# Stacking the parts of q and k in transfers of eight heads instead of four

## The chip, the cores and the metric

The kernel runs on one core of one Trainium2 chip. The metric is the device time of one execution in microseconds (us). Three runs of the kernel before gave 1882.24, 1886.31 and 1887.44 us; their median is 1886.31 us.

## The reference

The input is 8 sequences of 512 tokens with 256 features in float32. Two layers follow each other, each added to its own input:

- a delta-rule layer (16 heads of 16 features): projections, a short convolution over 4 tokens, a state that is updated token by token, a gated output, `x1 = x + delta(layernorm(x))`;
- a block on `y = layernorm(x1)`: causal softmax attention with 16 heads of 16 features, then a mixture of 8 experts, top 2, with its own residuals.

The change lies in the attention of the second layer: per batch (one sequence) and head, `softmax(q k^T / 4)` over 512 x 512 scores with a causal mask, in float32 accuracy.

## The kernel before

**Stages.** The program runs the stages `delta`, `attend`, `route`, `experts`, `combine` one after another. `attend` (L1325) takes about 500 us of the span, from 741 us to about 1253 us; only it changes.

**The attention's work.** Scores are made on TensorE (PE) in bfloat16, with full accuracy by splitting. Each projected q and k value (L1832) is cut in three bfloat16 parts, high, middle and low (ScalarE L1750 and L1752, GpSimd L1563, VectorE L1634 and L1639). The three parts of 128 features x 512 tokens go to a DRAM buffer `parts` in one transfer (`parts`, L1439, 384 KB, four a batch). From there they are gathered into a stack: for each head a column block whose 96 partitions are six pairings of the parts (`PARTS_Q`, `PARTS_K`, L1340), so that one matmul with 96 rows sums six partial products. There are two stacks, one for even and one for odd batches (`stack`, L1370; in the profile `x` for the even, whose memory lies in the later x1, and `attend_stack` for the odd ones).

**Filling a stack.** `stack_up(b, g)` (L1442) fills the four heads of group g of batch b: it waits until all four `parts` transfers of the batch have landed, and, from batch 2 on, until the key scores of batch b - 2 have read those heads (L1446). Then it issues 12 transfers (q and k, six row blocks each, L1449), each of 16 partitions x 4 heads x 1 KB = 64 KB. Four groups make 48 transfers a batch. Each transfer adds 16 to the semaphore `stacked[g]`, and `query_scores` of a head of this group waits for all 12 (L1850).

**The slots.** Every engine walks the same list of slots, 16 to a batch, one per head (L1518, L1597, L1721, L1798, L1936). In slot s PE computes `query_scores` of head s (L1846, 8 matmuls), whose block maxima VectorE reduces (`head_max`, L1647), then `key_scores` of the head that came 20 slots earlier (L1865), for ScalarE's exponential (L1774), and between them the side work named in `ATTEND_PE`: projections, value products, outputs and the mixing product. A query score waits for the head_max of the head before (L1852), for both use the same three banks from batch 1 on.

**The order of SP.** All transfers of `attend` are issued by SyncE (SP), in the order of `ATTEND_SP` (L1299). An entry (kind, index, offset) at a slot stands for batch slot // 16 + offset; the slots only order the entries, and what SP does next depends on the waits at their heads. Since SP's offsets run two batches ahead of PE's, one batch in SP's order is: `sums` 2 and 3 (`pack`, L1461: four transfers of 32 KB that gather the attention output, L1468, and one of 8 KB with the sums, L1470), `parts` 1 to 3 of the batch after next, the sums by row (L1475), their inverses back to DRAM after VectorE's reciprocal (`shares`, L1480, wait on L1677), the next rows (`rows`, L1433, 512 KB), the inverses spread over the features (`spread`, L1488, two transfers of 256 KB whose source is repeated 16 times), stack group 0, `sums` 0, stack groups 1 and 2, `maxima` (L1458), `sums` 1, `parts` 0, and after `sums` 2 and `parts` 1 of the next round stack group 3. Query scores of head 0 of the batch follow soon after group 0.

In what follows, b0 to b7 are the batches and h0 to h15 the heads of a batch in the query scores.

Of the kernel before, what the change touches and what calls it, by code (L numbers as in the profile page):

```python
# [14 lines left out]
HEADS, HEAD = 16, 16  # L15
# [272 lines left out]
def delta(nc, ps, ident, minus_half, x, Wq, Wk, Wv, Wg, Wb, conv_wq, conv_wk, conv_wv, norm_w, Wo, x1_dram):  # L288
# [1009 lines left out]
}  # L1298
ATTEND_SP = {  # L1299
    (4, 0): [("sums", 2, 0)],  # L1300
    (5, 0): [("parts", 1, 3), ("stack", 3, 2), ("sums", 3, 0)],
    (7, 0): [("parts", 2, 3), ("parts", 3, 3), ("by_row", 0, 0), ("shares", 0, 0)],
    (8, 0): [("rows", 0, 5)],
    (9, 0): [("spread", 0, 0)],
    (10, 0): [("stack", 0, 3), ("sums", 0, 1)],
    (12, 0): [("stack", 1, 3)],
    (13, 0): [("stack", 2, 3)],
    (14, 0): [("maxima", 0, 2), ("sums", 1, 1)],
    (15, 0): [("parts", 0, 4)],
}  # L1310
# [14 lines left out]
def attend(nc, ps, ident, minus_half, x1_dram, x1, y2, fWqT, fWkT, fWvT, fWoT, w_ln1):  # L1325
    QUAD = 4
    QUADS = HEADS // QUAD
# [9 lines left out]
    SIDE = (6, 7)  # L1337
    SCALES = 7
    AO_DMAS = 16 * (QUAD + 1)
    PARTS_Q, PARTS_K = (0, 0, 1, 1, 0, 2), (0, 1, 0, 1, 2, 0)  # L1340
    sems = []
    with ExitStack() as ctx:
        def sb(name, shape, dt=F32):
            return ctx.enter_context(nc.sbuf_tensor("attend_" + name, shape, dt))

        def sem(name):
            sems.append(nc.alloc_semaphore(name="attend_" + name))
            return sems[-1]
# [16 lines left out]
        sums = sb("sums", [P, HEADS * SEQ // P])  # L1365
# [4 lines left out]
        stack = [[stack0[:, 0], stack0[:, 1]], [stack1[:, 0], stack1[:, 1]]]  # L1370
# [7 lines left out]
        parts_dram = nc.dram_tensor("parts", (2, 3, BATCH, DIM, SEQ), BF16, kind="Internal").ap()  # L1378
# [8 lines left out]
        side_full, ynT_ready, hi_ready, full_ready = (sem("side_full"), sem("ynT_ready"), sem("hi_ready"),  # L1387
                                                      sem("full_ready"))
        rest_done, mid_done, lo_done, parts_out = sem("rest_done"), sem("mid_done"), sem("lo_done"), sem("parts_out")
        stacked = [sem(f"stacked{g}") for g in range(QUADS)]  # L1390
        v_ready, v_copied = sem("v_ready"), sem("v_copied")
        by_query, maxed, neg_ready, max_split = sem("by_query"), sem("maxed"), sem("neg_ready"), sem("max_split")
        max_out, max_stacked = sem("max_out"), sem("max_stacked")
        by_key, exp_done, selected, ao_ready = sem("by_key"), sem("exp_done"), sem("selected"), sem("ao_ready")
# [8 lines left out]
        def bank(kind, b, i):  # L1403
            return ps[:, SIDE[USE[kind, b, i] % 2], :]
# [10 lines left out]
        def query_banks(a):  # L1415

            return 3 * (a % 2) if a < HEADS else 0
# [8 lines left out]
        with nc.Block() as block:  # L1426
            @block.sync
            def _(sp):
# [10 lines left out]
                    sp.dma_start(parts_dram[w, :, b, g * P:(g + 1) * P, :].rearrange("a p t -> p a t"), part[:, n])\  # L1439
                        .then_inc(parts_out, 16)  # L1440

                def stack_up(b, g):  # L1442

                    sp.wait_ge(parts_out, 64 * (b + 1))
                    if b >= 2:
                        sp.wait_ge(by_key, HEADS * (b - 2) + QUAD * (g + 1))  # L1446
                    for w, of in enumerate((PARTS_Q, PARTS_K)):
                        for r, p in enumerate(of):
                            sp.dma_start(stack[b % 2][w][r * HEAD:(r + 1) * HEAD, g * QUAD:(g + 1) * QUAD, :],  # L1449
                                         parts_dram[w, p, b, g * QUAD * HEAD:(g + 1) * QUAD * HEAD]  # L1450
                                         .rearrange("(h d) t -> d h t", d=HEAD)).then_inc(stacked[g], 16)

                def maxima(b):
                    sp.wait_ge(max_out, b + 1)
# [17 lines left out]
                def sums_by_row(b):  # L1472
                    for g in range(QUADS):
                        sp.wait_ge(ao_out[g], AO_DMAS * (b + 1))
                    sp.dma_start(sums[:], sums_dram[b].rearrange("h (s t) -> (h s) t", s=P // HEADS))\  # L1475
# [15 lines left out]
                def prep(units, now):  # L1491
                    for kind, i, off in units:
                        b = now + off
                        if not 0 <= b < BATCH:
                            continue
                        if kind == "rows":
                            rows(b)
                        elif kind == "parts":
                            parts(b, i)
                        elif kind == "stack":  # L1500
                            stack_up(b, i)
                        elif kind == "maxima":
                            maxima(b)
                        elif kind == "sums":
                            pack(b, i)
                        elif kind == "by_row":
                            sums_by_row(b)
                        elif kind == "shares":
                            shares_to_dram(b)
                        elif kind == "spread":  # L1510
                            shares_spread(b)
# [92 lines left out]
            def _(dve):  # L1604
# [74 lines left out]
                def share(b, k):  # L1679
                    dve.wait_ge(spread, 16 * KT * (b + 1))  # L1680
                    for g in (2 * k, 2 * k + 1):
                        dve.wait_ge(ao_out[g], AO_DMAS * (b + 1))
                    to = packed[:, b % 2, k, :]
# [44 lines left out]
            def _(act):  # L1728
# [47 lines left out]
                def weighted(b, g):  # L1776
                    act.wait_ge(side_full, full_at("outputs", b, g))
                    if b:
                        act.wait_ge(ao_out[g], AO_DMAS * b)
                    nc.scalar.copy(ao[:, g, :], bank("outputs", b, g)).then_inc(ao_ready, 1)  # L1780
# [24 lines left out]
            def _(pe):  # L1805
# [40 lines left out]
                def query_scores(a):  # L1846

                    b, h = a // HEADS, a % HEADS
                    q, k_ = stack[b % 2]
                    pe.wait_ge(stacked[h // QUAD], 16 * 12 * (b + 1))  # L1850
                    if a >= HEADS:
                        pe.wait_ge(maxed, a)  # L1852
                    elif a >= 2:
                        pe.wait_ge(maxed, a - 1)
                    at = 0
                    for qt in QUERY_TILES:
                        col, n = at % 512, (qt + 1) * P
                        to = ps[:, query_banks(a) + at // 512, :]
                        nc.tensor.matmul(to[:, col:col + n], q[0:KSTACK, h, qt * P:(qt + 1) * P], k_[0:KSTACK, h, 0:n],  # L1859
                                         start=True, stop=False)  # L1860
                        m = nc.tensor.matmul(to[:, col + n - P:col + n], identb[:], mask_q[:], start=False, stop=True)  # L1861
                        at += n
                    m.then_inc(by_query, 1)
# [72 lines left out]
                for s in range(FIRST_SLOT, LAST_SLOT):  # L1936
                    prep(ATTEND_PE.get((s % HEADS, 0), ()), s // HEADS)
                    if 0 <= s < UNITS:
                        query_scores(s)
                    if LAG <= s < UNITS + LAG:  # L1940
                        key_scores(s - LAG)
                    prep(ATTEND_PE.get((s % HEADS, 2), ()), s // HEADS)
# [515 lines left out]
```

## Time and profile before

| What | us |
|---|---|
| Median of 3 runs (1882.24 to 1887.44) | 1886.31 |
| Profiled execution, own time | 1888.74 |
| Its span, first to last instruction | 1887.0 |
| PE busy over the span | 1509.7 (80%) |
| VectorE (DVE) busy | 1086.5 (58%) |
| ScalarE (ACT) busy | 763.0 (40%) |
| GpSimd (POOL) busy | 615.0 (33%) |
| Mean granted clock of TensorE | 0.878 |
| Stack transfers (L1449) in the trace | 384, 64 KB each |

Transfers by size and median time from issue to landing, as the page lists them: `parts` 384 KB, 2.7 us; the stacks 64 KB, 2.2 us; the rows `attend_x_b` 512 KB, 4.5 us; `attend_packed` 32 KB.

The span's busy shares are averages over five stages; the change touches one, so its own windows and its own waits are to be read. The timeline of SP shows when a transfer is issued and for how long SP is held by issuing it; the time to landing counts from the issue until the semaphore has its full count. In PE's timeline the bracket behind a row is the time that the engine stood idle before it, and what ended it. The granted clock is 1.00 at 2.4 GHz and 0.50 at 1.2 GHz.

### The profile page before, as it was taken

To read this page: it belongs to the slowest core of one execution; us is meant where nothing else is said; L and a number is where in the kernel's file an instruction comes from. 1 tells how busy PE (TensorE), PEld (TensorE's weight loads), DVE (VectorE), ACT (ScalarE), POOL (GpSimd) and SP (SyncE) were. 2 spreads that over 40 slices of the span, in tenths; PEclk is the share of its full clock that TensorE was granted. 3 is DMA by queue.
4 is the path that set the end of the run, shared out by engine and by line. 5 is a ranking of instruction groups with operands and counts; after the bars stand their busy time and mean duration, and the time that the engine had idled before them with its cause. 6 is when DMAs were issued, how large, how long until landed. Compare 5 with 4: busy or idle time off the path is not lost. (4 is left out here: it accounts for less than half of the span.)

```text
span 1887.0 us, 34585 instructions
## 1 busy us (share of the span) xinstructions
PE 1509.7 (80%) x12314; PEld 978.4 (52%) x12315; DVE 1086.5 (58%) x1835; ACT 763.0 (40%) x1412; POOL 615.0 (33%) x763
## 2 busy tenths in 40 slices
PE   4649878988888994778999988837689999999910
PEld 2436655656566673344555554426656666666600
DVE  3957996898699763586777764225922222222233
ACT  3436544645554551225555544613023333333300
POOL 2612722352253235324434332325021111111066
PEclk9759999988998997789999998965589999999965
DMA  3010002000200001353444432173211111111145
GB/s 56 1 23 7 13 12 41 13 12 20 34 13 13 19 25 51 105 164 100 119 127 134 119 114 63 32 245 133 86 45 44 44 45 47 47 44 44 31 124 152
DMA packets 112460, 120.91 MB, mean 64 GB/s; under 512 B 17980, under 2 KB 99656, under 8 KB 112328
## 3 DMA queue, kind: packets, MB, share of 16 engines
q1 hardware_dynamic: 100304, 96.01, 17.4%
q0 software_dynamic: 6528, 17.83, 3.5%
q10 hardware_dynamic: 5496, 5.27, 0.9%
q8 instruction: 88, 1.44, 0.3%
q14 instruction: 44, 0.36, 0.1%
HBM read 79.34 MB, written 35.13 MB: 61 GB/s over the span
## 5 line engine op out<-in xcount | busy, mean ns | idle before, releaser
L1647 DVE TENSOR_REDUCE attend_block_max<-ps 128x10 f32<-128x1280 f32 x128 | 190.4, 1490 | 103.4 <-PE ps L1861 102.7
L2378 DVE TENSOR_TENSOR experts_silu<-ps,experts_sig 128x512 f32<-128x512 f32 x72 | 49.8, 692 | 321.6 <-ACT experts_sig L2329 321.6
L1774 ACT ACTIVATE attend_probs<-ps 128x1280 f32<-128x1280 f32 x128 | 157.3, 1238 | 115.9 <-PE ps L1880 115.7
L538 POOL TENSOR_TENSOR delta_o_rms<-delta_o_rms,minus_half 128x16 f32<-128x16 f32 x32 | 97.5, 3046 | 296.9 <-DVE delta_o_rms L1149 242.8
L2246 POOL DMA_INDIRECT experts_x_in<-xn_by_token,row_token x72 | 68.3, 949 | 376.1 <-PE ps L2259 319.7
L1579 POOL TENSOR_SCALAR_AFFINE_SELECT attend_probs<-attend_probs 128x384 f32<-128x384 f32 x128 | 72.8, 569 | 206.3 <-ACT attend_probs L1774 206.3
L2269 PE MATMUL ps<-w_gate,experts_xT 128*128 x288 | 137.1, 599 | 0.7 <-issue 0.7
L2285 PE MATMUL ps<-w_down,experts_hT 128*128 x576 | 136.2, 380 | 0.4 <-issue 0.4
L2269 PE MATMUL ps<-w_up,experts_xT 128*128 x288 | 135.3, 592 | 0.0
L2329 ACT ACTIVATE experts_sig<-ps 128x512 f32<-128x512 f32 x72 | 43.0, 597 | 208.6 <-PE ps L2269 208.6
L2285 PEld LDWEIGHTS ps<-w_down,experts_hT 128*128 128x128 f32 x576 | 103.9, 190 | 11.8 <-issue 0.6
L1010 DVE SCALAR_TENSOR_TENSOR delta_work<-delta_pre,delta_taps,delta_work 128x1024 f32<-128x1024 f32 x72 | 93.3, 1300 | 28.7 <-ACT delta_work L813 28.0
L497 POOL TENSOR_TENSOR delta_k_norm<-delta_k_norm,minus_half 128x16 f32<-128x16 f32 x32 | 101.3, 3183 | 22.1 <-DVE delta_k_norm L995 22.1
L883 ACT ACTIVATE delta_BD<-delta_t_tok,delta_block_of 128x256 f32<-128x256 f32 x256 | 105.5, 498 | 0.0
L590 PE MATMUL ps<-delta_xT,delta_w_qkv 128*128 128x512 f32 x192 | 97.5, 646 | 7.9 <-ACT delta_gb L854 5.5
L1109 DVE TENSOR_TENSOR delta_PM<-ps,delta_causal 128x512 f32<-128x512 f32 x128 | 83.8, 685 | 25.3 <-PE ps L690 25.3
L1861 PE MATMUL ps<-attend_mask_q,attend_identb 128*128 128x128 bf16 x512 | 96.8, 226 | 0.0
L1100 DVE TENSOR_TENSOR delta_SBD<-ps,delta_head_mask 128x512 f32<-128x512 f32 x128 | 80.1, 683 | 20.6 <-PE ps L700 20.6
L690 PE MATMUL ps<-delta_QE,delta_qkvT 32*128 32x256 f32 x512 | 79.0, 427 | 15.3 <-DVE delta_PM L1109 8.9
L2269 PEld LDWEIGHTS ps<-w_up,experts_xT 128*128 128x128 f32 x288 | 54.9, 190 | 69.2 <-issue 69.2
L1859 PE MATMUL ps<-attend_stack 96*128 96x512 bf16 (+3 forms) x256 | 61.1, 315 | 27.7 <-DVE attend_block_max L1647 27.7
L1899 PE MATMUL ps<-attend_probs,attend_v_ones 128*32 128x512 f32 (+3 forms) x1024 | 80.7, 458 | 1.6 <-POOL attend_probs L1582 1.5
(253 smaller groups left out, 3215.3 us busy)
## 6 DMA issues: line engine op xcount, KB each, us to landing
parts<-attend_part SPq DMA_DIRECT2D x32, 384.0 KB, 2.7
x<-parts SPq DMA_DIRECT2D x192, 64.0 KB, 2.2
attend_stack<-parts SPq DMA_DIRECT2D x192, 64.0 KB, 2.2
y_by_expert<-experts_y SPq DMA_DIRECT2D x72, 128.0 KB
delta_x_in<-in_x SPq DMA_DIRECT2D x32, 128.0 KB, 5.6
delta_x_res<-in_x SPq DMA_DIRECT2D x32, 128.0 KB
x_by_token<-delta_x_res SPq DMA_DIRECT2D x32, 128.0 KB
attend_x_b<-x_by_token SPq DMA_DIRECT2D x8, 512.0 KB, 4.5
```

The costliest lines, as they stand in the source:

```text
L497: nc.gpsimd.tensor_tensor(k_norm[:, i], k_norm[:, i], minus_half[:, 0:HEADS], ALU.pow)\
L538: nc.gpsimd.tensor_tensor(o_rms[:, n % 2], o_rms[:, n % 2], minus_half[:, 0:HEADS], ALU.pow).then_inc(rms_ready, 1)
L590: m = nc.tensor.matmul(to, w_qkv[:, w, k, g * P:(g + 1) * P], xT[:, k, i % 2 * 4:i % 2 * 4 + 4, :], start=(k == 0), stop=(k == KT - 1))
L883: nc.scalar.activation(BD[:, :, b * CHUNK:(b + 1) * CHUNK], of, ACT.Copy, scale=block_of[:, b:b + 1])\
L1010: nc.vector.scalar_tensor_tensor(out=acc, in0=pre[:, u % 2, :, j:j + P], scalar=taps[:, w, g, j:j + 1], in1=acc, op0=ALU.mult, op1=ALU.add ...
L1109: nc.vector.tensor_tensor(PM[:, j].rearrange("p g e n -> p (g e) n"), bank("pt", n, j).rearrange("p (a n) -> p a n", a=4), causal[:].unsqu ...
L1647: nc.vector.tensor_reduce(block_max[:, b % 2, h, :], scores(query_banks(a)).rearrange("p (c n) -> p c n", n=P), AX_X, ALU.max).then_inc(ma ...
L1774: nc.scalar.activation(probs[:, v % PROBS, :], scores(key_banks(v)), ACT.Exp).then_inc(exp_done, 1)
L1861: m = nc.tensor.matmul(to[:, col + n - P:col + n], identb[:], mask_q[:], start=False, stop=True)
L1899: m = nc.tensor.matmul(to[32 * j:32 * j + 32, kt * P:], v_ones[:, kt, h, :], probs[:, (HEADS * b + h) % PROBS, AT[kt]:AT[kt] + COLS[kt]], ...
L2269: m = nc.tensor.matmul(ps[:, UP_BANK[s] + n, :], xT[:, s, k], w[:, bass.ds(e, 1), k, :].squeeze(1), start=(k == 0), stop=(k == KT - 1))
L2285: m = nc.tensor.matmul(ps[:, Y_BANK[s], 0:DIM], hT[:, s, k], wd[:, bass.ds(e, 1), k, :].squeeze(1), start=(k == 0), stop=(k == IT - 1))
```

## The change

The 48 transfers a batch become 24, each of 16 partitions x 8 heads x 1 KB = 128 KB. `stack_up(b, half)` fills heads 0 to 7 or 8 to 15; the two halves have a semaphore each, and `query_scores` waits for its half. The first half waits for eight key scores of batch b - 2 instead of four, the second for sixteen. In SP's order the first half stands where group 1 stood, behind `sums` 0, and the second half where group 3 stood, behind `parts` 1; the entries of groups 0 and 2 are gone.

```diff
 ATTEND_SP = {
     (4, 0): [("sums", 2, 0)],
-    (5, 0): [("parts", 1, 3), ("stack", 3, 2), ("sums", 3, 0)],
+    (5, 0): [("parts", 1, 3), ("stack", 1, 2), ("sums", 3, 0)],
     (7, 0): [("parts", 2, 3), ("parts", 3, 3), ("by_row", 0, 0), ("shares", 0, 0)],
     (8, 0): [("rows", 0, 5)],
     (9, 0): [("spread", 0, 0)],
-    (10, 0): [("stack", 0, 3), ("sums", 0, 1)],
-    (12, 0): [("stack", 1, 3)],
-    (13, 0): [("stack", 2, 3)],
+    (10, 0): [("sums", 0, 1)],
+    (12, 0): [("stack", 0, 3)],
     (14, 0): [("maxima", 0, 2), ("sums", 1, 1)],
     (15, 0): [("parts", 0, 4)],
 }
...
+    HALF = HEADS // 2
...
-        stacked = [sem(f"stacked{g}") for g in range(QUADS)]
+        stacked = [sem("stacked0"), sem("stacked1")]
...
-                def stack_up(b, g):
+                def stack_up(b, half):
 
                     sp.wait_ge(parts_out, 64 * (b + 1))
                     if b >= 2:
-                        sp.wait_ge(by_key, HEADS * (b - 2) + QUAD * (g + 1))
+                        sp.wait_ge(by_key, HEADS * (b - 2) + HALF * (half + 1))
                     for w, of in enumerate((PARTS_Q, PARTS_K)):
                         for r, p in enumerate(of):
-                            sp.dma_start(stack[b % 2][w][r * HEAD:(r + 1) * HEAD, g * QUAD:(g + 1) * QUAD, :],
-                                         parts_dram[w, p, b, g * QUAD * HEAD:(g + 1) * QUAD * HEAD]
-                                         .rearrange("(h d) t -> d h t", d=HEAD)).then_inc(stacked[g], 16)
+                            sp.dma_start(stack[b % 2][w][r * HEAD:(r + 1) * HEAD, half * HALF:(half + 1) * HALF, :],
+                                         parts_dram[w, p, b, half * HALF * HEAD:(half + 1) * HALF * HEAD]
+                                         .rearrange("(h d) t -> d h t", d=HEAD)).then_inc(stacked[half], 16)
...
-                    pe.wait_ge(stacked[h // QUAD], 16 * 12 * (b + 1))
+                    pe.wait_ge(stacked[h // HALF], 16 * 12 * (b + 1))
```

## Rows read from the trace of the kernel before

**Rows 1.** Windows, one steady batch: busy us per engine, granted clock, DMA share, GB/s.

```profile
950.00:1000.00 50.00, 46.40 (x375) 27.80 (x374) 37.75 (x55) 29.47 (x35) 20.48 (x47) 1.00 0.47 131
```

**Rows 2.** Waits of PE over the span: us in total, times, longest.

```profile
PE ps L1859 <- DVE attend_block_max L1647: 46.6, 46, 2.3
...
PE ps L1859 <- DMA x<-parts: 1.8, 1, 1.8
```

**Rows 3.** Waits of SP, 900 to 1000 us: total, times, longest.

```profile
SPq L1480 <- DVE attend_sums L1677: 15.4, 2, 9.0
```

**Rows 4.** Timeline of SP around the first stack of b4: start, us held, transfers.

```profile
961.64 0.34 SPq L1480 DMA_DIRECT2D shares<-attend_sums  x1
...
963.11 1.32 SPq L1488 DMA_DIRECT2D attend_shares<-shares  x2
964.52 5.57 SPq L1449 DMA_DIRECT2D x<-parts  x12
970.19 2.47 SPq L1468 DMA_DIRECT2D attend_packed<-attend_ao  x4
...
973.35 11.99 SPq L1449 DMA_DIRECT2D x<-parts  x24
```

**Rows 5.** Timeline of PE, h0 of b4 and the work before it.

```profile
975.18 1.94 PE L1832 MATMUL ps<-attend_ynT,attend_wk 128*128 128x512 f32 x4
976.95 0.38 PE L1859 MATMUL ps<-x 96*128 96x512 bf16 x1
```

**Rows 6.** L1449, landing after issue: group 0 of b4, then groups 1 and 2.

```profile
DMA to landing us min/median/max: 3.6/4.5/4.9
...
DMA to landing us min/median/max: 2.0/2.2/2.9
```

**Rows 7.** Windows, 835.6 to 842 us, twelve stack and two `parts` transfers.

```profile
835.60:842.00 6.40, 6.40 (x24) 3.07 (x24) 2.41 (x3) 1.23 (x3) 0.96 (x2) 0.59 0.70 229
```

**Rows 8.** Time that an issue holds SP, ns min/median/max, by source line.

```profile
L1449 SPq DMA_DIRECT2D x<-parts x192: 302/426/1778, 782.7 to 1101.3; - x192
...
L1433 SPq DMA_DIRECT2D attend_x_b<-x_by_token x8: 359/370/470, 744.3 to 1012.7; - x8
...
L1468 SPq DMA_DIRECT2D attend_packed<-attend_ao x128: 507/589/1257, 865.6 to 1228.2; - x128
```

**Rows 9.** Timelines of SP and PE, first stack and h0 of b7.

```profile
1116.26 6.99 SPq L1449 DMA_DIRECT2D attend_stack<-parts x12
...
1127.94 0.59 PE L1859 MATMUL ps<-attend_stack 96*128 96x512 bf16 x1 [0.61 <-DVE attend_block_max L1647]
```

**Rows 10.** Timelines of SP and PE, first stack and h0 of b0.

```profile
782.67 18.56 SPq L1449 DMA_DIRECT2D x<-parts  x36
...
791.59 0.39 PE L1859 MATMUL ps<-x 96*128 96x512 bf16 x1 [1.78 <-DMA x<-parts]
```

**Rows 11.** Timelines, b3: ACT's copy for `sums` 2, PE's key scores, h8.

```profile
935.71 0.58 ACT L1780 COPY attend_ao<-ps 128x512 f32<-128x512 f32 x1
...
936.94 0.71 PE L1880 MATMUL ps<-attend_stack 99*128 99x512 bf16 x4
...
952.33 0.38 PE L1859 MATMUL ps<-attend_stack 96*128 96x512 bf16 x1
```

**Rows 12.** Windows of 4 us before and at a fall of the clock.

```profile
824.00:828.00 4.00, 1.55 (x12) 0.92 (x12) 3.86 (x11) 1.08 (x2) 3.55 (x7) 0.90 0.45 131
828.00:832.00 4.00, 1.66 (x9) 0.85 (x8) 2.16 (x3) 0.58 (x1) 0.20 (x1) 0.50 0.49 144
```

**Rows 13.** Timeline of PE, h15 and the next h2: at full clock, then half.

```profile
923.28 0.38 PE L1859 MATMUL ps<-x 96*128 96x512 bf16 x1 [1.13 <-DVE attend_block_max L1647]
...
933.03 0.39 PE L1859 MATMUL ps<-attend_stack 96*128 96x512 bf16 x1
...
1124.62 0.59 PE L1859 MATMUL ps<-x 96*128 96x512 bf16 x1 [1.13 <-DVE attend_block_max L1647]
...
1138.13 0.39 PE L1859 MATMUL ps<-attend_stack 96*128 96x512 bf16 x1
```

## The prediction

> **What bounds the kernel now.** The change touches only the order of SP's queue in the attention, so I read that stage alone: first the windows of a steady batch, then who PE waits for, then SP's own waits and its timeline, and last the places where a stack is first read. In a steady batch of 50 us PE is busy for 46.4 us at a granted clock of 1.00, 93% [rows 1]; the DMA engines' mean share is 0.47. PE's idle time at the query scores belongs to `head_max`: 46.6 us in 46 waits. For a stack transfer it waits once, 1.8 us [rows 2], and that is h0 of the very first batch [rows 10]. So in the steady batches no stack is late. Nor is SP's time the limit: it stands still for 15.4 us in two batches, 7.7 us in each, until VectorE has inverted the sums [rows 3]. This wait pins SP's round to VectorE's slot: whatever SP saves ahead of it turns into a longer wait. What can move the time is the distance from that point to h0, for SP's group 0 comes right behind it.
>
> **The change part by part.**
>
> *Fewer issues.* An issue of the twelve takes 5.57 / 12 = 0.464 us of SP [rows 4]; 24 fewer a batch give back 11.1 us. All of it lies beside PE's 46.4 us and ends in SP's wait of rows 3: worth 0 in the steady batches. It would be worth 11.1 us a batch if SP had no slack, which 7.7 us of standing still excludes. The bytes are the same.
>
> *The price of an issue with twice the rows.* The trace has no stack transfer of 128 KB. The nearest rows from both sides: the rows' transfer of 512 KB holds SP 0.370 us, a pack of 32 KB 0.589 us, a stack of 64 KB 0.426 us [rows 8]. The time goes with the shape and not with the size, so I take 0.464 us with its gap, as now; the ends are 0.37 and 0.93 us (double).
>
> *The first half of a batch, the critical part.* In b4 SP now begins group 0 at 964.52 and PE reads h0 at 976.95, right behind the projection that began at 975.18 and without an idle bracket [rows 4, 5]: 12.43 us. The same distance is 12.4 us in b3, b5 and b6 (one of the four is shown), and 11.68 us in b7 [rows 9]. After the change `sums` 0 goes first, 973.35 - 970.19 = 3.16 us, and then twelve issues for eight heads, the last of which starts 11 x 0.464 = 5.10 us later. That is 8.26 us, and 12.43 - 8.26 = 4.17 us are left for the last transfer to land (3.42 us in b7). Now, 64 KB land in 2.2 us with a quiet queue (at most 2.9), but in 4.5 us (at most 4.9) when they come behind the 512 KB of rows and the 512 KB of `spread` [rows 6]. Bounds for a batch therefore: at 2.9 us h0 is not touched; at 4.9 us it is 4.9 - 4.17 = 0.73 us late. A single issue of 1.778 us [rows 8] adds 1.35 us to the quiet case, 8.26 + 1.35 + 2.9 = 12.51 against 12.43, 0.1 us late, which is inside. I take the value by the work of the DMA engines. In b4 the last transfer of group 0 was issued at 964.52 + 5.10 = 969.62 and landed up to 4.9 us later, 974.52. The engines have 12 x 64 KB = 0.79 MB more to move before h0. At 229 GB/s with a share of 0.70, that is 327 GB/s when full [rows 7], it takes 2.4 us: 976.9 against 976.95. With the steady batch's 131 / 0.47 = 279 GB/s [rows 1] it takes 2.8 us: 977.3, 0.4 us late. Nearest to the stack's own traffic is rows 7: 0.1 us a batch, in the three batches that have rows ahead (b3 to b5). In b6 and b7 no rows are left to load; the quieter queue leaves them on time. For b2 and b1 SP issues the first stack well ahead, and nothing is charged.
>
> The Trainium skill, "DMA: Bandwidth & Descriptors", section "Why a DMA increments its semaphore by 16 and not by 1", says that a transfer runs on the largest number of engines up to 16 that divides the slowest dimension of both sides. The source of `spread` has 8 heads slowest, so by the rule its 512 KB queue on eight of sixteen engines, and it speaks against the change: the mean share of the engines understates what the first half waits behind. The 4.5 us of rows 6 beside 2.2 us agree. Without the rule I would let h0 be early by 12.43 - 8.26 - 2.2 = 2.0 us; by it h0 is on time to 0.73 us late.
>
> *Its wait.* It asks for eight key scores of b - 2 instead of four. The eighth is computed five slots, 5 x 50 / 16 = 16 us, before h0, so before SP arrives. Behind this wait stand `maxima` and `sums` 1; both come earlier than now, by 12 issues.
>
> *The second half.* In b3 `sums` 2 needs ACT's copy, which ends at 936.29, and the half needs the last key score of b1, which ends at 937.65 [rows 11]. SP: 936.3 + 3.16 + about 0.5 for `parts` 1 = 939.9, last issue at 945.0, landed by 947.9 at 2.9 us. h8 is read at 952.33: 4.4 us to spare, cost 0. If that cover went, the loss is what goes beyond 4.4 us. `sums` 3 behind it goes out earlier than now.
>
> *The start.* In b0 nothing but the rows of 782.27 stands before the stack, and PE waits for it: h0 at 791.59, 1.78 us idle [rows 10]. Twelve issues at 18.56 / 36 = 0.516 us as now; twice the bytes. If the issues are last, only the last transfer's own 64 KB more count, 0.07 MB / 327 GB/s = 0.2 us; if the engines are, 0.79 MB, 2.4 us. 1.57 MB at 327 GB/s need 4.8 us, less than the 6.2 us of issuing, so I take 0.4 us, near the lower end. The later heads of b0 have the time that groups 1 and 2 had.
>
> *Sum.* 3 x 0.1 + 0.4 = 0.7 us on the profiled execution's 1888.7 (span 1887.0 and 1.7 around it), 1889.4; that execution stands 2.4 us above the median of 1886.3, so 1887.0 for the median. Bounds without a rival: nothing lost and the 1.8 us wait of rows 2 gone, -1.8; five batches at 0.73 and a start at 2.4, +6.1.
>
> **Rivals.**
>
> *A, h0 late and the clock with it (slower).* Around h0 PE already idles for `head_max`, 1.13 us at h15 [rows 13]. Before the clock fell at 828 us PE had been busy for 1.55 of 4 us [rows 12]. If h0 waits 1 us or more in addition, the same could happen in b3 to b6. The price of one fall: from h15 to the next h2 takes 933.03 - 923.28 = 9.75 us at full clock and 1138.13 - 1124.62 = 13.51 us at b7, where it fell [rows 13]: 3.8 us, and up to 5.7 us, since b7 has no projection of 1.94 us [rows 5] in that stretch. Four falls and 1 us in five batches: 4 x 3.8 + 5 = 20 us, about 1907. It decides from a landing of 5.2 us (4.17 + 1), above the 4.9 us of rows 6; for it speaks that these transfers are twice as large.
>
> *B, the issue costs double (slower).* The change then doesn't shorten SP's queue. Twelve issues take 5.6 us more, the landing being the quiet 2.2 us: 8.26 + 5.6 + 2.2 - 12.43 = 3.6 us in five batches and 5.6 us at the start, 24 us, with falls of the clock 39 us: 1910 to 1926. Against it: 512 KB in 0.370 us.
>
> *C, the freed queue moves something that is late (faster).* `maxima` and `sums` go out up to 11 us earlier; if that and the start spare one low-clock stretch (3.8 to 5.7 us) and the first 1.8 us, the time is 1879 to 1881. Against it: nothing in rows 2 waits for either.
>
> The Trainium skill, the same page, "Rules for kernel authors", says that transfers under 64 KB are mostly overhead and should be coalesced. The issue time that this saves is real here, but rows 3 show it off the path.
>
> **How the numbers follow.** 0.3% is 5.7 us; a measurement of this kernel can hardly tell less. The forecast has a chance of 0.64 (0.58 within 0.3%, 0.03 on each side from scatter: the three runs alone spread over 5.2 us), A 0.17 (0.13 beyond, 0.04 with one fall or none, inside), B 0.05, C 0.14 (0.10 beyond, 0.04 inside). Faster 0.13, same 0.66, slower 0.21. The forecast's bounds are 1884.5 to 1892.4; with the spread of the runs and a single fall of the clock the range is 1881.5 to 1894.
>
> **What would show it.** Right: L1449 with 192 issues of about 0.43 us; in SP's timeline one group of twelve behind `sums` 0 and one behind `parts` 1; SP's wait for VectorE longer by about 10 us a batch; no, or short, waits of L1859 for a stack at h0 of b3 to b7, landing there 4 us or more; as long from h0 to h0 as now. Wrong: idle brackets of over 1 us before h0 by DMA, a granted clock under 1.00 between 850 and 1100 us, issues of 0.8 us or more, or PE's 46.4 us in 50 falling or rising.

## The result, and the profile after

The kernel after takes 1946.27 us, the median of four runs (1940.5 to 1952.31); four runs of the kernel before beside it gave 1884.28 (1881.21 to 1887.44). The ratio is 1.0329, interval 1.0289 to 1.037: slower by 62 us. Forecast were 1887.0 us and a range of 1881.5 to 1894.

The profiled execution took 1943.39 us with a span of 1941.7; before, 1888.74 and 1887.0. First the page's list of busy times, and its list of transfers (count, size, median us from issue to landing):

```profile
PE 1531.9 (79%) x12314; PEld 986.7 (51%) x12315; DVE 1085.5 (56%) x1835; ACT 762.5 (39%) x1412; POOL 610.5 (31%) x763
...
q1 hardware_dynamic: 97232, 95.99, 21.9%
...
x<-parts SPq DMA_DIRECT2D x96, 128.0 KB, 6.1
...
attend_stack<-parts SPq DMA_DIRECT2D x96, 128.0 KB, 5.7
```

PE does the same 12314 instructions and is busy 22.2 us longer with them (21.6 of these in the attention), the mark of a lower clock: its mean over the span went from 0.878 to 0.864. SP's queue moves as many bytes in fewer packets (97232; before 100304), yet the transfers hold the DMA engines for 21.9% of the span instead of 17.4%. And a stack transfer lands 6 us after its issue, not 2.2. Twice the bytes would explain twice the time, not almost three times.

PE's waits (us in total, times, longest), to be read against [rows 2]:

```profile
PE ps L1859 <- DVE attend_block_max L1647: 37.7, 41, 1.7
...
PE ps L1859 <- DMA x<-parts: 25.5, 7, 7.3
PE ps L1859 <- DMA attend_stack<-parts: 23.5, 7, 5.8
```

One wait of 1.8 us for a stack has become 14 of 49.0 us. They stand at the first head of both halves, in all eight batches: h0 in seven (b0 7.29, b1 4.78, b3 to b7 3.03 to 5.78 us), h8 in seven (1.27 to 3.17 us). PE's timeline at three of them, the bracket being the idle time and what ended it: h0 of b0, then h8 of b3, then h0 of b4 behind its projection.

```profile
794.56 0.61 PE L1859 MATMUL ps<-x 96*128 96x512 bf16 x1 [7.29 <-DMA x<-parts]
...
972.48 0.39 PE L1859 MATMUL ps<-attend_stack 96*128 96x512 bf16 x1 [1.27 <-DMA attend_stack<-parts]
...
995.34 1.94 PE L1832 MATMUL ps<-attend_ynT,attend_wk 128*128 128x512 f32 x4
...
1000.82 0.39 PE L1859 MATMUL ps<-x 96*128 96x512 bf16 x1 [3.55 <-DMA x<-parts]
```

SP's side of the same three, in the order of time: the first half of b0, the second half of b3, then b4's way from the shares to its first half, which answers to [rows 4].

```profile
780.14 6.85 SPq L1449 DMA_DIRECT2D x<-parts  x12
...
958.71 7.47 SPq L1449 DMA_DIRECT2D attend_stack<-parts  x12
...
981.79 0.34 SPq L1480 DMA_DIRECT2D shares<-attend_sums  x1
...
983.27 1.31 SPq L1488 DMA_DIRECT2D attend_shares<-shares  x2
984.67 2.46 SPq L1468 DMA_DIRECT2D attend_packed<-attend_ao  x4
...
987.82 5.77 SPq L1449 DMA_DIRECT2D x<-parts  x12
```

From the shares to the first half SP takes 987.82 - 981.79 = 6.03 us; the forecast was (964.52 - 961.64) + 3.16 = 6.04. Everything up to the issue came as forecast. What did not is the time from the first issue until PE could read:

| | Forecast, us | Measured, us |
|---|---|---|
| First half of b4 (h0) | 977.05 - 967.68 = 9.4 | 1000.82 - 987.82 = 13.0 |
| Second half of b3 (h8) | 947.9 - 939.9 = 8.0 | 972.48 - 958.71 = 13.8 |
| First half of b0 (h0) | 9.3 | 794.56 - 780.14 = 14.4 |

How fast a half drains is best read where nothing else moves beside it, at the second half of b1: the two `parts` transfers ahead of it have landed by 844.9 us, before its own first landing at 846.1. The rows are issue ns min/median/max, first and last issue, and then the landing:

```profile
L1449 SPq DMA_DIRECT2D attend_stack<-parts x12: 430/431/486, 842.5 to 847.8; - x12
...
DMA to landing us min/median/max: 3.7/6.4/8.9
```

The landing grows along the queue. With the shortest for the first and the longest for the last, twelve landings lie 5.3 + 8.9 - 3.7 = 10.5 us apart, 10.5 / 11 = 0.95 us for 128 KB: 138 GB/s. The forecast had 327. The window in which these transfers alone are under way says the same (columns as below: 135 GB/s, at a share of 1.13):

```profile
846.00:856.00 10.00, 7.90 (x45) 4.35 (x44) 7.50 (x8) 4.84 (x5) 3.07 (x7) 0.88 1.13 135
```

Over all sixteen halves the same working gives 0.78 to 0.99 us a transfer, the shortest at the first half of b1, where already the first landing took 4.8 us. So 138 GB/s is the rate of a quiet queue and not a constant, but every half needs 12.4 to 14.5 us from its first issue to its last landing.

Windows (busy us of PE, PEld, DVE, ACT, POOL, granted clock, DMA share, GB/s), with twelve of these transfers under way:

```profile
929.00:942.00 13.00, 8.80 (x68) 4.52 (x56) 9.16 (x22) 6.47 (x8) 4.17 (x10) 1.00 0.93 146
```

and the kernel before, with 24 of 64 KB under way:

```profile
923.00:935.00 12.00, 10.63 (x91) 6.16 (x92) 10.09 (x18) 6.11 (x8) 6.16 (x12) 1.00 0.41 121
```

Nearly the same GB/s, at a share of 0.93 against 0.41. So the share is no scale on which a rate "when full" can be read; what it counts besides moving bytes shows in e1.

Around h0 of b4, the wait and then the clock:

```profile
996.00:1000.00 4.00, 1.27 (x3) 0.20 (x2) 2.37 (x10) 1.86 (x3) 0.86 (x2) 1.00 0.87 119
1000.00:1004.00 4.00, 2.72 (x19) 1.55 (x20) 2.09 (x2) 1.52 (x2) 0.21 (x1) 0.76 0.02 4
1004.00:1008.00 4.00, 4.00 (x24) 1.71 (x25) 2.69 (x3) 1.42 (x2) 1.60 (x4) 0.50 0.10 23
1008.00:1012.00 4.00, 4.00 (x44) 2.33 (x35) 1.25 (x1) 0.70 (x1) 3.51 (x9) 0.89 0.37 122
```

PE stands idle until h0, works 1.27 us of 4, and from about 1002 us on the granted clock is at the lower level (0.50, 1.2 GHz) for some 7 us, parts of three windows, while PE is busy for most of the time.

The 54.7 us by which the span grew, from these rows: waits for a stack 49.0 - 1.8 = +47.2; PE's busy time +22.2; waits for `head_max` 46.6 - 37.7 = -8.9, probably because a stack that is late gives VectorE time to catch up. Together 60.5. The other -5.8 is spread over waits that I did not follow up.

### The profile page after: what moved, and what is told of

Read it like the earlier page. It is cut to its first block and busy times, and to the rows that moved or that the text cites. A ratio compares the mean times of both kernels' runs of the same rounds, so it can differ in the third digit from the quotient of the medians.

```text
span 1941.7 us, 34381 instructions
## 1 busy us (share of the span) xinstructions
PE 1531.9 (79%) x12314; PEld 986.7 (51%) x12315; DVE 1085.5 (56%) x1835; ACT 762.5 (39%) x1412; POOL 610.5 (31%) x763
## 3 DMA queue, kind: packets, MB, share of 16 engines
q1 hardware_dynamic: 97232, 95.99, 21.9%
## 5 line engine op out<-in xcount | busy, mean ns | idle before, releaser
L1861 PE MATMUL ps<-attend_mask_q,attend_identb 128*128 128x128 bf16 x512 | 101.6, 234 | 0.0
L1859 PE MATMUL ps<-x 96*128 96x512 bf16 (+3 forms) x256 | 63.8, 328 | 41.3 <-DMA x<-parts 25.5
```

## The experiments

Theories for the late halves. One (D) is the destination: each transfer writes only 16 neighbouring partitions, and these take data at a limited rate. One (S) is the source, the strided rows of `parts` in DRAM. A third (N) is the transfer of eight heads as such. The last is the new places in SP's order, with other traffic ahead of the halves. All edits are to the kernel after unless said otherwise; the kernel before had medians of 1884.12, 1882.99 and 1882.9 us beside the three groups of runs (e1 to e4, e5 to e8, e9 and e10).

**e1_spread: the same transfers onto partitions six apart.** Row block r goes to partitions r, r + 6, ... r + 90; source, bytes, count, order and waits stay. q and k are permuted alike, so the products are the same sums.

```diff
-    sp.dma_start(stack[b % 2][w][r * HEAD:(r + 1) * HEAD, half * HALF:(half + 1) * HALF, :],
+    sp.dma_start(stack[b % 2][w][r:KSTACK:6, half * HALF:(half + 1) * HALF, :],
```

> The changed kernel, but the 16 partitions of a transfer lie six apart (row r of a stack part goes to partition 6 d + r, for q and k alike) instead of next to each other; the same rows, bytes, order and waits. Theory D (the 16 neighbouring partitions of the destination limit the drain to about 138 GB/s): a 128 KB transfer then follows the one before by 0.45 to 0.6 us instead of 0.95, the half lands about 8 us after its first issue instead of 12.4 to 14.5, the waits of L1859 for a stack fall from 49 us to under 10, and the time to 1884 to 1895 us. Rival S (the source, rows 16 KB apart in DRAM, limits it) and rival N (eight rows of 1 KB per engine and transfer are slow as such): landing and time as with the change, 1940 to 1952 us.

1893.16 us in ten runs, ratio 1.0041 (1.0026 to 1.0057). L1449 over the span, then the second half of b1 (window 835 to 844):

```profile
L1449 SPq DMA_DIRECT2D attend_stack<-parts x96: 561/600/1770, 817.1 to 1159.7; - x96
...
  PE ps L1859: 8.2, 5
...
DMA to landing us min/median/max: 2.4/2.6/4.0
...
L1449 SPq DMA_DIRECT2D attend_stack<-parts x12: 599/600/612, 835.6 to 842.7; - x12
...
DMA to landing us min/median/max: 2.5/2.6/2.7
```

The landing no longer grows along the queue: 2.5 to 2.7 us for all twelve. Of 49.0 us of waits 8.2 are left, in five places, h0 of b0 the longest (3.63). The destination sets the rate; source, order and the eight heads of a transfer, untouched here, do not. SP's queue, with the same 97232 packets and 95.99 MB, holds the DMA engines for 16.7% of the span instead of 21.9%: the difference was time in which they were held up at the target. A new price shows: an issue with such a destination holds SP 600 ns instead of 431. The half is now paced by issuing, 7.1 / 11 = 0.645 us for 128 KB, at least 203 GB/s.

**e2_pitch: another row pitch in DRAM.** `parts` gets rows of 576 elements, of which 512 are used.

```diff
-        parts_dram = nc.dram_tensor("parts", (2, 3, BATCH, DIM, SEQ), BF16, kind="Internal").ap()
+        parts_dram = nc.dram_tensor("parts", (2, 3, BATCH, DIM, SEQ + 64), BF16, kind="Internal").ap()
```

> The changed kernel, but a row of the DRAM buffer of the parts takes 1152 bytes instead of 1024, so that the eight rows that one engine reads for a transfer lie 18 KB apart instead of 16 KB; the same bytes, order and waits. Rival S (the source's pitch limits the drain): landing intervals fall from 0.95 us to 0.5 to 0.6, time 1884 to 1895 us. Theory D (destination) and rival N (eight rows as such): no change, 1940 to 1952 us.

1951.01 us (two runs), ratio 1.0353 (1.0321 to 1.0384); 50.1 us of waits in 14 places, landing 2.9/5.8/10.4 us. Rows 1152 bytes apart instead of 1024 change nothing.

**e3_four_own: the new order with the old transfers.** Each half is issued as its two groups of four heads, 24 transfers of 64 KB, with the four semaphores of before.

```diff
+                    for g in (2 * half, 2 * half + 1):
...
-    pe.wait_ge(stacked[h // HALF], 16 * 12 * (b + 1))
+    pe.wait_ge(stacked[h // QUAD], 16 * 12 * (b + 1))
```

> The changed order of SP's queue (both groups of a half behind sums 0 or behind parts 1), but transfers of four heads, 48 a batch, with a semaphore for each group of four heads as before. If the loss comes from what a head has to wait for: h0 waits for twelve transfers of 64 KB, issued 3.2 us later than before, which leaves 4.2 us to land against 2.2 to 4.9: 1884 to 1892 us, and waits for a stack under 8 us. If it comes from the new places in the queue (the half behind sums 0, the other behind parts 1): 1930 us or more.

1885.47 us in eight runs, ratio 1.0011 (0.9994 to 1.0027). Waits for a stack and landing, over the span:

```profile
  PE ps L1860: 2.6, 2
...
DMA to landing us min/median/max: 2.0/2.2/3.9
```

The places in SP's order, the traffic ahead and the later waits on `by_key` cost nothing that can be measured. What remains of the change is the transfer of eight heads and what a head awaits.

**e4_four_half: as e3, but with the two semaphores.** h0 and h8 wait for all 24 transfers of their half.

```diff
-    pe.wait_ge(stacked[h // HALF], 16 * 12 * (b + 1))
+    pe.wait_ge(stacked[h // HALF], 16 * 24 * (b + 1))
```

> As the kernel with four-head transfers in the changed order, but with the changed kernel's two semaphores: h0 and h8 wait for 24 transfers of 64 KB. If only the bytes awaited count, since 64 KB every 0.464 us and 128 KB every 0.95 us are the same 138 to 141 GB/s: the half lands 24 x 0.464 + 2.2 = 13.3 us after its first issue, as with the change (12.4 to 14.5), and the time is 1935 to 1955 us. If the transfer of eight heads is slow by itself (rival N, and four heads drain faster): landing at 11.5 us or less, 1915 us or less.

1940.9 us (two runs), ratio 1.0299 (1.0264 to 1.0334):

```profile
  PE ps L1860: 47.7, 14
...
DMA to landing us min/median/max: 2.1/2.2/4.1
```

Each transfer lands in 2.2 us as before, and yet nearly the whole loss is back: the halves are complete 12.8 to 14.4 us after their first issue, as in the kernel after (12.4 to 14.5). The 64 KB transfers are paced by SP, one in 0.464 us [rows 4], which is 141 GB/s (0.47 to 0.54 us over the halves here), and the 128 KB transfers by their destination, at 138 GB/s. So the kernel before was issuing at about the pace at which this destination takes the larger transfers. Its short landing was no reserve, and fewer, larger issues could not fill a stack faster. No 64 KB transfer was issued faster, so what the destination would take of those beyond 141 GB/s is not shown. What the change does is to let h0 wait for 1.57 MB where it waited for 0.79 MB.

**e5_first: the first half earlier in SP's order,** ahead of `sums` 0.

```diff
-    (10, 0): [("sums", 0, 1)],
-    (12, 0): [("stack", 0, 3)],
+    (10, 0): [("stack", 0, 3), ("sums", 0, 1)],
```

> The changed kernel with the first half in front of sums 0 instead of behind it (its old place in the queue), nothing else. If h0's loss is the landing of the first half alone, the half starts 3.16 us earlier and h0 is that much less late in b2 to b7: the waits of 2.9, 3.9, 3.6, 3.0, 5.0 and 5.8 us shrink to 0 to 2.7 us, the waits for stacks fall from 49 to about 32 us, and with the shorter stretches at half clock the time falls to 1915 to 1930 us. If the drain of eight-head transfers slows as they come closer behind the spread and the rows (they then share the engines), the gain is under half of that: 1932 us or more.

1932.98 us (two runs), ratio 1.0259 (1.0223 to 1.0294), with 35.6 us of waits in 12 places. The 3.16 us that SP saves do not arrive in full, the second of the two expected outcomes (the 2.9 us that I counted there at h0 stand at h8 of b2). L1448 is the first half of b4:

```profile
L1448 SPq DMA_DIRECT2D x<-parts x12: 402/430/438, 980.9 to 986.1; - x12
...
DMA to landing us min/median/max: 5.0/8.3/11.0
```

Complete only 5.2 + 11.0 = 16.2 us after the first issue: nearer behind the rows and `spread`, the half starts to drain later (first landing 5.0 us, with the change 3.8). Of 62 us, 13 come back.

**e6_grouped: another order of the row blocks.** Blocks 0 and 2 (partitions 0 to 15 and 32 to 47) of q and k go one after the other, then 1 and 3, then 4, then 5; bytes, targets and count stay.

```diff
-                    for w, of in enumerate((PARTS_Q, PARTS_K)):
-                        for r, p in enumerate(of):
+                    for rows in ((0, 2), (1, 3), (4,), (5,)):
+                        for w, of in enumerate((PARTS_Q, PARTS_K)):
+                            for r in rows:
```

> The changed kernel with the twelve transfers of a half in another order: first the four whose 16 partitions begin at 0 and 32 (q and k), then the four at 16 and 48, then the two at 64, then the two at 80, instead of 0, 16, 32, 48, 64, 80 for q and then for k. If the limit of the drain is a way into SBUF that partitions 0 to 15 and 32 to 47 share (another one 16 to 31 and 48 to 63), transfers in flight then meet on it: 128 KB every 1.1 to 1.2 us instead of 0.95, the half lands 15 to 17 us after its first issue, time 1960 to 1990 us. If the limit is each partition's own (one engine writes one partition), neighbours of another group don't help: no change, 1940 to 1952 us.

1989.85 us (two runs), ratio 1.056 (1.0519 to 1.0602). Waits over the span, then the second half of b1 (window 852 to 858):

```profile
  PE ps L1860: 81.1, 15
...
L1450 SPq DMA_DIRECT2D attend_stack<-parts x12: 430/431/485, 852.1 to 857.5; - x12
...
DMA to landing us min/median/max: 3.8/7.4/10.6
```

(5.4 + 10.6 - 3.8) / 11 = 1.11 us for 128 KB: 118 GB/s where the order of the change has 138 (1.0 to 1.2 us over the halves). Blocks 0 and 2 have no partition in common. Sent one after the other they are slower, so they share a way into the memory, as 1 and 3 do. This order also brings the blocks of q and k with the same partitions nearer together; but already the first two landings of a half, blocks 0 and 2 of q, are 1.20 us apart (the median of the sixteen halves, 109 GB/s), and blocks 0 and 1 in the kernel after 0.94 us.

**e10_apart: the blocks that share, further apart,** in the order 0, 1, 4, 2, 3, 5.

```diff
-                        for r, p in enumerate(of):
+                        for r in (0, 1, 4, 2, 3, 5):
+                            p = of[r]
```

> The changed kernel with the six row blocks of q and of k issued in the order 0, 16, 64, 32, 48, 80 (by first partition) instead of 0, 16, 32, 48, 64, 80, so that transfers that share a way into SBUF stand three apart more often. If three or more transfers overlap in flight: the drain rises from 138 to 150 to 180 GB/s, the half lands 10 to 12.5 us after its first issue, 1905 to 1930 us. If only a transfer and the one behind it overlap: no change, 1940 to 1952 us.

1948.75 us (two runs), ratio 1.0349 (1.0303 to 1.0396), waits 50.6 us in 14 places, landing 2.9/5.9/9.2 us: no change against two apart. This fits a transfer that overlaps a little with the next one in the queue and with no later one; more distance brings nothing.

**e9_before_grouped: the kernel before with the order of e6,** transfers of 64 KB and own semaphores.

> The kernel before (four-head transfers of 64 KB, 48 a batch, its own order of SP's queue), with the twelve transfers of a group ordered by their partitions: four at 0 and 32, four at 16 and 48, two at 64, two at 80. If transfers of 64 KB meet the same limit (128 KB every 1.2 us when neighbours share the way, so 64 KB every 0.6 us, more than the 0.464 us of an issue), they queue: the time to landing rises through each run of four by about 0.14 us a transfer, the median from 2.2 to 2.4 us or more, h0 has 4.1 us of room behind group 0 and the others have more, so the time stays at 1880 to 1892 us. If 64 KB transfers are exempt from it: landing 2.2 us flat, 1880 to 1890 us. The landing tells them apart, not the time.

1902.49 us (six runs, 1890.43 to 1906.69), ratio 1.0095 (1.0063 to 1.0127):

```profile
  PE ps L1860: 12.9, 4
...
DMA to landing us min/median/max: 2.2/3.9/9.9
```

The landing goes from 2.2 to 3.9 us in the median: in this order the target is slower than the issuing, and the queue grows with small transfers too. The expectation for the time missed (it was 1880 to 1892): I had counted on 4.1 us of room at h0, but 6.40 us of the waits stand at h0 of b0, which has no such room, and 6.5 at h0 of b1, b3 and b5, where it was not enough (in b5 group 0 takes 15.0 us from its first issue to its last landing).

**e7_spread_first: e1 and e5 together.** The two edits are shown above.

> Transfers of eight heads onto partitions six apart, and the first half in front of sums 0: the landing 9.6 to 10.7 us after the first issue, 3.1 us earlier than with the spread partitions alone, against 12.4 us to h0. The waits of 0.5 to 1.7 us at h0 in b4 to b7 go away, that at the start (3.6 us) stays: 1884 to 1890 us, no more than 0.3% from the kernel before. If a wait remains, the issue of 0.60 us or the rows and the spread in front of the half hold it up: 1890 to 1896 us.

1889.13 us (ten runs), ratio 1.0025 (1.001 to 1.0041). Two waits for a stack are left, 4.4 us, 3.19 of them at h0 of b0, where twelve issues of 0.60 us are the path. The eight heads in one transfer can thus be had for 0.1 to 0.4%, and they bring nothing, because what they save is SP's time [rows 3].

**e8_four_eight_four: the kernel before with groups of 4, 8 and 4 heads,** 36 transfers a batch: h0 waits for 64 KB transfers as before, only the middle group is of 128 KB.

```diff
+    SPLIT = (0, QUAD, 3 * QUAD, HEADS)
...
-    pe.wait_ge(stacked[h // QUAD], 16 * 12 * (b + 1))
+    pe.wait_ge(stacked[(h + QUAD) // (2 * QUAD)], 16 * 12 * (b + 1))
```

> The kernel before, but groups 1 and 2 as one group of eight heads (36 transfers a batch: twelve of 64 KB for h0 to h3 in the old place, twelve of 128 KB for h4 to h11, twelve of 64 KB for h12 to h15). Eight-head transfers land about 14 us after their first issue, h4 is read about 16 us after it. If the slow drain costs only where a head waits for it: 1880 to 1890 us, no waits for a stack beyond the first. If the busier engines or the slow transfer as such cost (through the other transfers, or PE's reads): 1895 us or more.

1889.16 us (ten runs), ratio 1.0028 (1.0012 to 1.0045). The middle group of one batch (window 926 to 934):

```profile
L1450 SPq DMA_DIRECT2D attend_stack<-parts x12: 309/431/1777, 926.6 to 933.0; - x12
...
DMA to landing us min/median/max: 2.9/5.4/8.1
```

It drains as slowly as the halves of the change, 12.6 to 14.8 us from first issue to last landing, and in the steady batches one head waits for it, h4 of b4 for 0.24 us: three waits, 4.3 us, of which 1.97 and 2.12 stand in b0. The kernel is 6 us slower than the one before, and the waits, 2.5 us more, do not explain all of it; the rest I did not follow up. So a slow transfer by itself costs no more than 0.3% here (0.12 to 0.45%). The 3.3% come where a head that is next in PE's order awaits it.

No kernel of the study is faster than the kernel before. In a steady batch PE is at 46.4 us of 50 [rows 1], and the stacks were in time.

## Why the prediction was wrong, step by step

**Right: SP.** 192 issues of L1449 at a median of 431 ns (forecast about 0.43 us), so rival B's doubled issue did not come. SP reached the first half within 0.01 us of the forecast, the new `by_key` wait held nobody, and the saved 11 us a batch went into waits. Only their place is another one: not at VectorE, as forecast, but in two batches 21.7 us at `maxima` (L1458) for ScalarE, a wait that those batches did not have before. At L1480 it is 17.2 us instead of 15.4 [rows 3]. SP's waits from 920 to 1040 us:

```profile
SPq L1458 <- ACT attend_max_rows L1767: 21.7, 2, 11.2
SPq L1480 <- DVE attend_sums L1677: 17.2, 2, 8.9
```

**Right: the cover.** I had 4.17 us between the last issue of the first half and h0. Measured in b4: the projection ends and h0 could go at 1000.82 - 3.55 = 997.27; the last issue is at 993.2; 4.07 us.

**Wrong: the landing, the one term that decided.** The step was: "I take the value by the work of the DMA engines", with 0.79 MB more to move "at 327 GB/s when full" = 2.4 us. The last transfer of b4 landed 7.6 us after its issue, so that h0 was 7.6 - 4.07 = 3.5 us late (0.1 forecast):

```profile
L1449 SPq DMA_DIRECT2D x<-parts x12: 303/428/433, 987.8 to 993.2; - x12
...
DMA to landing us min/median/max: 3.8/5.9/7.6
```

Two things were wrong in it. The 327 GB/s came from a window [rows 7] in which half of the traffic were `parts` transfers, written to DRAM from 128 partitions; that is not the rate of transfers that end in 16 partitions. And it divided by the share of the engines, which counts waiting at the target as work (e1). The rate was to be had from [rows 4] with another question: twelve times 64 KB in 5.57 us are 141 GB/s, and no row showed these transfers going faster. As a lower bound on the target's rate it allowed any drain from 141 GB/s upward; at 141 the half takes 11.2 us to arrive, and with the 2.2 us of a landing h0 comes 13.4 us after the first issue: 13.0 was measured. I took the upper end by a row of another kind, and left this one out of the range. Nor did the rows ahead of the half decide, by which I chose the batches: in b6 and b7, which I left on time because none are loaded there, h0 is 5.01 and 5.78 us late, and in b1, where I charged nothing, 4.78.

The Trainium skill, "SBUF — State Buffer", section "Door 1: The DMA port swizzle (why `[64,N]` ≈ `[32,N]`)", states that partitions 0 to 15 are reached through 4 of 16 ports, that 32 partitions further on lie the same ports, and that 1 MiB into 0 to 15 ran at 104 GB/s, with some 109 as the limit. By that limit 1.57 MB take an estimated 14.4 us, a rival that I did not weigh. The runs agree in kind: 118 GB/s with the blocks that share sent together (e6), 0 and 2 disturbing each other, 203 and more when spread (e1). In size they agree for two such blocks in a row (1.20 us, 109 GB/s); in the order of the change 138 GB/s were measured, above that limit, and there the measurement decides.

**Wrong: 64 KB landings used for 128 KB,** in the second half (4.4 us to spare at a landing of 2.9) and at the start (0.4 us). Both used the quiet 2.2 to 2.9 us of [rows 6], though the text itself said that the trace has no stack transfer of 128 KB. h8 was late in seven batches by 1.27 to 3.17 us, and h0 of b0 by 7.29 us instead of 1.8 + 0.4. Of the 47.2 us of new waits, 15.6 lie at h8 and 5.5 at the start, places to which I gave nothing or next to nothing.

**Rival A had the place and the mechanism, not the size.** h0 late and the clock falling behind it, "from a landing of 5.2 us": it was 7.6 in b4. Its price assumed 1 us a batch, 20 us in all; h0 came 3 to 6 us late in six batches beside b0, the clock cost another 22.2 us of busy time, and 1907 became 1946. Rival C did not come: `maxima` stood waiting for ScalarE, and h0 of b0 waited 7.29 us, where C had the 1.8 us gone. The waits for `head_max` did shrink by 8.9 us, but that is not what it named, and PE was held up elsewhere.

## What to carry to other kernels

Before transfers are joined, ask what paces them now: bytes per issue divided by the time between issues is a rate, and if the target takes no more than that, larger transfers only make the first reader wait for more bytes. A landing time that is short because the issuer is slow says nothing about how the same bytes land when they are issued faster. And a rate that is carried from one transfer to another has to come from one with the same partitions at its end; the share of the DMA engines doesn't supply it.

## What the hardware showed that I had not expected

- Sixteen neighbouring partitions took 138 GB/s in transfers of 128 KB (0.95 us each) and kept up with 141 GB/s of issued 64 KB transfers; sixteen partitions six apart took at least 203 GB/s, with SP as the limit (e1).
- The order of the targets counts: blocks 32 partitions apart sent one after the other, 118 GB/s, and 43.6 us more (1989.85 against 1946.27).
- An issue costs SP time by the pattern of its target: 431 ns with neighbouring partitions, 600 ns with partitions six apart, both of 128 KB.
- The DMA engines' share counts the time in which they are held up: 0.41 at 121 GB/s before, 0.93 at 146 GB/s after; for the same packets and bytes of SP's queue 21.9% of the span in the kernel after and 16.7% in e1.
